# Second graph layer by pairs of chunks, with GpSimd taking the subtractions

### What does this kernel compute?

```python
def _L1_gnn_ref(x, adj):
    ...
    def _mobius_add(x, y):
        x2 = jnp.sum(x * x, axis=-1, keepdims=True)
        y2 = jnp.sum(y * y, axis=-1, keepdims=True)
        xy = jnp.sum(x * y, axis=-1, keepdims=True)
        num = (1.0 + 2.0 * xy + y2) * x + (1.0 - x2) * y
        den = 1.0 + 2.0 * xy + x2 * y2
        return num / jnp.maximum(den, EPS)
    ...
    def _logmap(y, x):
        u = _mobius_add(-x, y)
        un = jnp.clip(jnp.linalg.norm(u, axis=-1, keepdims=True), EPS, 1.0 - 1e-05)
        return 2.0 / _lambda_x(x) * jnp.arctanh(un) * (u / un)
    ...
    mask = adj > 0
    logs = jax.vmap(lambda xi: _logmap(x, xi))(x)
    v = jnp.sum(jnp.where(mask[..., None], logs, 0.0), axis=1)
    return _expmap(v, x)

# reference()
h = jnp.maximum(_layernorm(x, axis=-1), 0.0)
x = x + _L1_gnn_ref(h, adj)
```

### What does the change do?

Two neighbouring chunks form a batch. Steps whose operands are all in SBUF (GpSimd's multiplication, masking and subtraction, ScalarE's activations except the relu, VectorE's product of weights) take both chunks in one instruction of 1024 columns. Steps that touch PSUM, and the relu between two of them, stay at 512 columns. Every ring has a depth of its own, 4, 6 or 8 chunks. GpSimd takes all subtractions but the last batch's; the last batch's multiplication, subtraction and masking are VectorE's. The lags between steps count batches now. TensorE's order of products, sums and transposes is changed accordingly.

```diff
 ALPHA = 0.2
-R = 6
-W_LAG, LO_LAG, SUM_LAG = 4, 6, 7
+R = {"dist": 8, "prod": 4, "inv_s": 8, "atn": 4, "w": 4, "w_up": 6, "w_lo": 4}
+LOG_LAG, W_LAG, UP_LAG, LO_LAG, SUM_LAG = 2, 3, 4, 5, 6
...
+NB = NCH // 2
+BATCHES = [CHUNKS[2 * b] + CHUNKS[2 * b + 1] for b in range(NB)]
...
-        ring = {n: [carve(CH) for _ in range(R)] for n in
-                ("dist", "prod", "inv_s", "atn", "w", "w_up", "w_lo")}
+        rings = {n: carve(R[n] * CH) for n in R}
...
+        def one(n, c):
+
+            return rings[n][:, c % R[n] * CH:(c % R[n] + 1) * CH]
+
+        def two(n, b):
+
+            r = 2 * b % R[n]
+            return rings[n][:, r * CH:(r + 2) * CH]
...
-            for c in range(NCH + W_LAG):
-                if c < NCH:
-                    pool.wait_ge(S["invs_ready"], c + 1)
-                    nc.gpsimd.tensor_tensor(ring["dist"][c % R], ring["dist"][c % R], ring["inv_s"][c % R],
-                                            ALU.mult).then_inc(S["un_ready"], 1)
-                if W_LAG <= c < NCH - LATE + W_LAG:
-                    b = c - W_LAG
+            for p in range(1, NB + UP_LAG):
+                b = p - 1
+                if b < NB - 1:
+                    pool.wait_ge(S["invs_ready"], b + 1)
+                    nc.gpsimd.tensor_tensor(two("dist", b), two("dist", b), two("inv_s", b), ALU.mult)\
+                        .then_inc(S["un_ready"], 1)
+                b = p - UP_LAG
+                if 0 <= b < NB - 1:
                     pool.wait_ge(S["w_ready"], b + 1)
-                    if b >= R:
-                        pool.wait_ge(S["sum1_done"], b - R + 1)
-                    for s, n, j, i in runs(CHUNKS[b], True):
-                        nc.gpsimd.tensor_tensor(ring["w_up"][b % R][:, s * P:(s + n) * P],
-                                                ring["w"][b % R][:, s * P:(s + n) * P],
+                    if b >= R["w_up"] // 2:
+                        pool.wait_ge(S["sum1_done"], 2 * b + 2 - R["w_up"])
+                    for s, n, j, i in runs(BATCHES[b], True):
+                        nc.gpsimd.tensor_tensor(two("w_up", b)[:, s * P:(s + n) * P], two("w", b)[:, s * P:(s + n) * P],
                                                 mask8[:, j, i * P:(i + n) * P], ALU.mult).then_inc(S["wup_ready"], 1)
-                if 1 <= c <= NCH and not on_vector(c - 1):
-                    b = c - 1
+                b = p - LOG_LAG
+                if 0 <= b < NB - 1:
                     pool.wait_ge(S["ln_ready"], b + 1)
-                    nc.gpsimd.tensor_tensor(ring["atn"][b % R], ring["atn"][b % R], ring["dist"][b % R],
-                                            ALU.subtract).then_inc(S["atn_ready"], 1)
+                    nc.gpsimd.tensor_tensor(two("atn", b), two("atn", b), two("dist", b), ALU.subtract)\
+                        .then_inc(S["atn_ready"], 1)
 
             pool.wait_ge(S["coef_x"], 1)
             nc.gpsimd.tensor_tensor(sq, h_feat, over_features(stat(13)), ALU.mult).then_inc(S["along_x"], 1)
 
         wup_count = [0]
-        for ch in CHUNKS:
-            wup_count.append(wup_count[-1] + len(runs(ch, True)))
+        for b in range(NB):
+            wup_count.append(wup_count[-1] + len(runs(BATCHES[b], True)))
...
+            def pair(p, k):
+
+                distance(2 * p, 2 * k)
+                act.wait_ge(S["w_ready"], p - 3)
+                log_plus(p - LOG_LAG, (k - LOG_LAG) % 4)
+                log_minus(p - LOG_LAG, (k - LOG_LAG) % 4)
+                distance(2 * p + 1, 2 * k + 1)
+                inverse_root(p, k)
 
...
+            with act.Fori(4, NB - NB % 4, 4) as p0:
+                for k in range(4):
+                    pair(p0 + k, k)
+            for p in range(NB - NB % 4, NB):
+                pair(p, p % 4)
+            for p in range(NB, NB + LOG_LAG):
+                act.wait_ge(S["w_ready"], p - 3)
+                log_plus(p - LOG_LAG, (p - LOG_LAG) % 4)
+                log_minus(p - LOG_LAG, (p - LOG_LAG) % 4)
...
+            def turn_weights(c):
+
+                pe.wait_ge(S["w_ready"], c // 2 + 1)
+                if c >= 2:
+                    pe.wait_ge(S["wlo_ready"], c - 1)
+                last = None
+                for s, (j, i) in enumerate(CHUNKS[c]):
+                    if i != j:
+                        last = nc.tensor.transpose(ps[:, 2 + c % 2, s * P:(s + 1) * P],
+                                                   one("w", c)[:, s * P:(s + 1) * P], idf[:, :])
+                if last is None:
+                    pe.sem_inc(S["wt_ready"], 1)
+                else:
+                    last.then_inc(S["wt_ready"], 1)
+
+            for p in range(NB + SUM_LAG):
+                for h in range(2):
+                    if p >= SUM_LAG:
+                        sums(2 * (p - SUM_LAG) + h)
+                    if h == 0 and p + 1 < NB:
+                        gram(2 * p + 2)
+                    if UP_LAG <= p < NB + UP_LAG:
+                        turn_weights(2 * (p - UP_LAG) + h)
+                if p + 1 < NB:
+                    gram(2 * p + 3)
...
+            def hold(c):
+
+                v.wait_ge(S["gram_ready"], c + 1)
+                for s, n, j, i in runs(CHUNKS[c], True):
+                    last = dve.scalar_tensor_tensor(held[c % 2][:, s * P:(s + n) * P], b_row[:, i * P:(i + n) * P],
+                                                    st[:, 6, j:j + 1], ps[:, c % 2, s * P:(s + n) * P],
+                                                    ALU.mult, ALU.max)
+                last.then_inc(S["held_ready"], 1)
+
+            def differ(c):
+
+                v.wait_ge(S["held_ready"], c + 1)
+                dve.scalar_tensor_tensor(one("dist", c), held[c % 2], -KAPPA, ps[:, c % 2, :], ALU.mult, ALU.add)\
+                    .then_inc(S["diff_ready"], 1)
+
+            def multiply(c):
+
+                v.wait_ge(S["dist_ready"], c + 1)
+                dve.scalar_tensor_tensor(one("prod", c), one("dist", c), DMIN, ps[:, c % 2, :], ALU.add, ALU.mult)\
+                    .then_inc(S["p_ready"], 1)
+
+            def weights(b):
+
+                if b < NB - 1:
+                    v.wait_ge(S["atn_ready"], b + 1)
+                if b >= R["w"] // 2:
+                    v.wait_ge(S["wup_ready"], wup_count[b - R["w"] // 2 + 1])
+                    v.wait_ge(S["wt_ready"], 2 * b + 2 - R["w"])
+                dve.tensor_tensor(two("w", b), two("atn", b), two("inv_s", b), ALU.mult).then_inc(S["w_ready"], 1)
+
+            for p in range(NB + LO_LAG):
+                if p < NB:
+                    hold(2 * p)
+                    differ(2 * p)
+                if p >= LO_LAG:
+                    lower(2 * (p - LO_LAG))
+                if p < NB:
+                    hold(2 * p + 1)
+                    multiply(2 * p)
+                    differ(2 * p + 1)
+                if p >= LO_LAG:
+                    lower(2 * (p - LO_LAG) + 1)
+                if p < NB:
+                    multiply(2 * p + 1)
+                if W_LAG <= p < NB + W_LAG - 1:
+                    weights(p - W_LAG)
+                b = NB - 1
+                if p == NB:
+                    v.wait_ge(S["invs_ready"], NB)
+                    dve.tensor_tensor(two("dist", b), two("dist", b), two("inv_s", b), ALU.mult)\
+                        .then_inc(S["un_ready"], 1)
+                if p == NB + 2:
+                    v.wait_ge(S["ln_ready"], NB)
+                    step(dve.tensor_tensor(two("atn", b), two("atn", b), two("dist", b), ALU.subtract))
+                    weights(b)
+                    v.wait_ge(S["w_ready"], NB)
+                    v.wait_ge(S["sum1_done"], 2 * b + 2 - R["w_up"])
+                    for s, n, j, i in runs(BATCHES[b], True):
+                        last = dve.tensor_tensor(two("w_up", b)[:, s * P:(s + n) * P], two("w", b)[:, s * P:(s + n) * P],
                                                  mask8[:, j, i * P:(i + n) * P], ALU.mult)
                     last.then_inc(S["wup_late"], 1)
```

More of the change, by code:

```diff
@@ L58 @@
 H_MAX = 8.1
[L59 to L65, removed]
 def runs(chunk, diagonal):
@@ L362, in _, with inverse_root @@
             to_operand(3, 0)
-            def inverse_root(c, slot):
-                act.wait_ge(S["p_ready"], c + 1)
-                nc.scalar.activation(ring["prod"][slot], ring["prod"][slot], ACT.Ln, bias=eps_col[:, 0:1])\
+            def inverse_root(b, k):
+                act.wait_ge(S["p_ready"], 2 * b + 2)
+                nc.scalar.activation(two("prod", k), two("prod", k), ACT.Ln, bias=eps_col[:, 0:1])\
                     .then_inc(S["lift_ready"], 1)
-                act.wait_ge(S["lift_ready"], c + 1)
-                nc.scalar.activation(ring["inv_s"][slot], ring["prod"][slot], ACT.Exp,
-                                     scale=-0.5).then_inc(S["invs_ready"], 1)
@@ L372, in log_plus @@
-            def log_plus(b, slot):
+                act.wait_ge(S["lift_ready"], b + 1)
```

(70 more changed lines are left out.)

### What did one profiled run look like?

One profiled execution on the slowest core, in us unless ns is written; L12 is line 12 of the kernel. 1 busy time (PEld: TensorE's weight loads), 2 busy tenths in 40 slices (PEclk: granted clock), 3 DMA queues, 4 the chain that ended last, 5 costly groups with the idle time before them and its releaser, 6 DMA issues.

```text
span 574.6 us, 5985 instructions
## 1 busy us (share of the span) xinstructions
PE 438.2 (76%) x2203; PEld 207.2 (36%) x2208; DVE 384.8 (67%) x549; ACT 282.6 (49%) x365; POOL 182.5 (32%) x153
## 2 busy tenths in 40 slices
PE   0478889999999996678878778670190489999977
PEld 0221222233333335135545455460180312222667
DVE  6768884011101055699999999978849999677555
ACT  0475865622221013787766777722119794555210
POOL 5350553500000003398998898820000000000000
PEclk9995999999999998678999999996556679999989
DMA  5994000000000000000000000000000000000001
GB/s 176 427 420 193 2 0 1 0 1 0 1 0 1 0 1 0 2 1 0 1 0 1 0 2 0 1 0 1 0 1 0 0 0 1 2 0 2 1 1 37
DMA packets 7482, 18.35 MB, mean 32 GB/s; under 512 B 5280, under 2 KB 5408, under 8 KB 5408
## 3 DMA queue, kind: packets, MB, share of 16 engines
q1 hardware_dynamic: 7456, 18.00, 8.0%
HBM read 17.47 MB, written 0.52 MB: 31 GB/s over the span
## 4 chain that ended last, share of the span: by engine, by line
PE 47%; DVE 21%; POOL 16%; ACT 10%; issue 4%; DMA 1%; another core or an unknown queue 0%; ACTq 0%; DVEq 0%; POOLq 0%
PE ps L574 20%; POOL big L255 7%; POOL big L247 5%; PE ps L778 4%; PE ps L836 4%; ACT big L430 4%; POOL big L261 4%; DVE rowmax L938 2%; PE ps L547 2%; PE ps L782 2%; PE ps L769 2%; PE ps L503 2%; DVE ps L1165 2%; PE ps L537 1%; PE ps L742 1%
## 5 line engine op out<-in xcount | busy, mean ns | idle before, releaser
L574 PE MATMUL ps<-big,ht 128*64 128x512 f32 x384 | 84.3, 594 | 0.0
L674 PE MATMUL ps<-big,feat 128*66 128x128 f32 (+3 forms) x368 | 61.1, 315 | 0.0
L503 PE MATMUL ps<-idf,feat 128*64 128x128 f32 (+1 forms) x64 | 12.2, 356 | 53.6 <-DVE feat L889 25.6
L674 PEld LDWEIGHTS ps<-big,feat 128*66 128x66 f32 x368 | 44.4, 139 | 23.6 <-issue 15.9
L247 POOL TENSOR_TENSOR big<-big 128x512 f32<-128x512 f32 x34 | 44.4, 1305 | 24.9 <-ACT big L369 24.9
L957 DVE TENSOR_TENSOR ht<-ps,st 128x512 f32<-128x512 f32 x6 | 4.1, 691 | 69.6 <-PE ps L587 69.6
L439 ACT ACTIVATE big<-ps,st 128x1024 f32<-128x1024 f32 x32 | 35.6, 1113 | 29.2 <-PE ps L769 29.2
L255 POOL TENSOR_TENSOR big<-big,mask 128x512 f32<-128x512 f32 (+3 forms) x39 | 49.1, 1269 | 0.0
L663 PE MATMUL ps<-big 128*128 128x512 f32 (+3 forms) x92 | 44.0, 585 | 6.6 <-DVE big L1061 6.1
L1057 DVE TENSOR_TENSOR big<-big 128x512 f32<-128x512 f32 x34 | 46.9, 1378 | 0.3
L1165 DVE SCALAR_TENSOR_TENSOR ps<-big,st 128x1024 f32<-128x1024 f32 x32 | 41.3, 1292 | 8.2 <-ACT big L439 7.3
(11 more groups left out here) (232 smaller groups left out, 804.1 us busy)
## 6 DMA issues: line engine op xcount, KB each, us to landing
big<-in_adj_t SPq DMA_DIRECT2D x16, 1024.0 KB, 20.5
xs<-in_x SPq DMA_DIRECT2D x1, 512.0 KB, 4.2
out<-xs SPq DMA_DIRECT2D x4, 128.0 KB, 2.0
idf<-in_ident SPq DMA_DIRECT2D x1, 64.0 KB, 3.8
w_sb<-in_w SPq DMA_DIRECT2D x1, 32.0 KB, 2.3
bias_sb<-in_bias SPq DMA_DIRECT2D x1, 32.0 KB, 4.3
sel_sb<-in_sel SPq DMA_DIRECT2D x1, 2.0 KB, 2.4
wkq<-in_w_k SPq DMA_DIRECT2D x1, 2.0 KB, 2.2
```

The lines of the kernel that those rows point to most:

```text
L574: last = nc.tensor.matmul(ps[h * D:(h + 1) * D, 6 + n % 2, :], src, attn[:, j, c * CH:(c + 1) * CH], start=(j == 0), stop=(j == T - 1))
L674: return nc.tensor.matmul(ps[0:AUG, bank, (i % TC) * P:(i % TC + k) * P], src, w, start=first, stop=True, skip_group_check=True)
```

### How fast was the old version?

| | before |
|---|---|
| time, median of 3 runs | 574.83 us (569.59 to 577.1) |
| the profiled execution's own time | 576.69 us |
| its span | 574.6 us |
| TensorE busy | 438.2 us (76%) |
| VectorE busy | 384.8 us (67%) |
| ScalarE busy | 282.6 us (49%) |
| GpSimd busy | 182.5 us (32%) |
| chain that ended last, by engine | TensorE 47%, VectorE 21%, GpSimd 16%, ScalarE 10% |

### Did it help?

Change in run time: -0.42%.

The kernel after takes 572.59 us (median of 20 runs), the kernel before 575.88 us (median of 20 runs on the same chips). Over all these runs the ratio is 0.9958, with a 95% interval of 0.9937 to 0.9978. The change makes the kernel faster, by 0.4%: clear of no change, but well within 2%.

The account below looks back on a forecast made before the run. The prediction took VectorE to bound the second layer before and GpSimd after. Its terms, -4 us for steady pairs, +3 for the start and +3 for the tail, gave about +2 us: 577 us, 8 times in 10 between 566 and 590.

Parts of the forecast that it names:

- no change beyond 2%: Whole kernel: the time stays within 2% of the kernel before, chance 0.54; faster by over 2% 0.20, slower 0.26.
- VectorE limits before: Second layer before the change: VectorE does not rest, busy 103.47 of 104 us, with 8.64 us a pair of chunks.
- VectorE and GpSimd take turns on SBUF by whole instructions: Second layer, steps on SBUF alone: one engine waits out the other's whole instruction; VectorE's product of weights takes 1.68 us.
- A pair gains about 0.3 us: 13 steady pairs give 4 us.: Steady part of the second layer: each pair of chunks, 8.64 us before, gets about 0.3 us shorter, -4 us in all.
- GpSimd's 8.3 us a pair: GpSimd after the change: 7.3 us of steps, 1.2 if it waits out the product, with splits about 8.3 us a pair.
- The bottleneck goes from VectorE to GpSimd.: Second layer after the change: GpSimd limits at 7.3 to 8.5 us a pair, VectorE needing 5.8 to 8.3.
- A first pair needs two chunks before GpSimd starts (about 3 us): Start of the second layer: GpSimd must wait for two chunks instead of one, which loses about 3 us.
- The last pair's chain ... some 5 us, part of it covered: End of the second layer: roughly eight steps each grow by 0.55 us or somewhat more, counted as +3 us.
- The strongest case for slower: Second layer: the wide product always waits a whole GpSimd step and the engines wait on each other, 9.2 us a pair, 589 us.

### Why was the prediction wrong?

The prediction was 577 us, 2 us slower, within 566 to 590 us, with "no change beyond 2%" as the likeliest case. Measured were 572.6 against 575.9 us, 0.4% faster: inside the range, but on the other side. The forecast was a sum of three terms: -4 us for 13 steady pairs, +3 for the start, +3 for the tail. In the profiles they are -8.9 us (the last 26 of the 34 chunks on their way through PSUM), -5.3 (the first eight) and +12.3. All three were off, two of them against the third, so that the time came within 5 us is luck. The main cause of the outcome is this: the subtractions that leave VectorE gain more than the whole change does, and the tail of the layer gives most of it back. With the subtractions moved alone, all else as before, the kernel took 568.6 us, ratio 0.9873. With the wide steps and their lags, but a subtraction in four left on VectorE, it took 577.3 us, ratio 1.0020. All together gave 0.9958, with the tail (from VectorE's last step on products in PSUM to the end of the layer's sums) grown from 16.9 to 29.1 us.

- **VectorE limits before.** Right. It was busy for 117.14 of the 117.70 us from 253.6 to 371.3 us, and moving its subtractions alone took the chunks' passage through PSUM from 139.5 to 129.0 us. Busy time holds waits for SBUF here, and the chain that ended last ran through GpSimd's steps for 82% of the stretch from 260 to 371 us; that GpSimd got more work and the kernel became faster is what shows VectorE's list to be the limit.
- **VectorE and GpSimd take turns on SBUF by whole instructions.** Right. A wide product on VectorE (1.28 us without a wait) that starts inside a GpSimd step of 2.36 us ends 1.08 us after that step's end.
- **"A pair gains about 0.3 us: 13 steady pairs give 4 us."** This is the first step that failed. A pair gained 0.77 us (8.64 to 7.87) by the starts of a repeated step, and the last 13 pairs gained 8.9 us in all on their way through PSUM. The term that was mis-sized is GpSimd's 8.3 us a pair, taken as the time of a pair, which charged GpSimd for waiting out VectorE's product and for splits. In the trace its three steps took 2.36 + 2.02 + 2.36 = 6.7 us, and the product falls into the 1.0 us in which GpSimd waits for ScalarE.
- **"The bottleneck goes from VectorE to GpSimd."** Wrong for the change, where neither is full (95.66 and 87.57 of 102.40 us): in nearly every pair VectorE waits 0.3 to 0.5 us for a relu that stands behind two wide logarithms on ScalarE, and its product waits out GpSimd's subtraction. It is right for the subtractions moved alone, where GpSimd was busy for 89.00 of 89.00 us.
- **"A first pair needs two chunks before GpSimd starts (about 3 us)" lost.** Wrong in sign. The first eight chunks passed PSUM in 22.9 us instead of 28.2. GpSimd does start later (its first multiplication at 238.0 us, before the change at 236.3), but no wait on these chunks' way through PSUM ends with it. By the traces 2.1 us of the gain come in the first six chunks (16.6 us instead of 18.8), where VectorE waits for ScalarE's relu: ScalarE's first logarithm stands ahead of the sixth chunk's relu, at 243.8 us, where before it stood ahead of the third's, at 238.8. The other 3.2 us come in chunks seven and eight, in which VectorE had two products and a subtraction before (1.73, 1.46 and 1.48 us) and has none now. That is in part work put off; how much of it comes back in the tail was not measured.
- **"The last pair's chain ... some 5 us, part of it covered": +3 us.** The mechanism named was too small a part. The tail grew by 12.3 us. If the parts add up, 2.1 us of this come with the moved subtractions (19.0 us with them alone). Another 4.5 us come from one order on VectorE: it masked the last batch's weights, 2.9 us, ahead of the transposed weights that TensorE stood waiting for, and with these first the tail was 24.6 us and the kernel 568.4 us. The last 5.6 us, from 19.0 to 24.6, were not taken apart by a run. That they are TensorE's sums, put off by lags that count pairs (12 chunks behind instead of 7), is argued and not shown: at the last PSUM step TensorE has 24.54 us of matmuls left against 13.72 before, in the kernel with the better order it is busy for 22.71 of the 24.6 us, and its last group there is 42 sums in 6.03 us, where before the change it was 30 in 4.50. What is shown is that fewer sums alone do not help while VectorE's order stands: without the sums by the transposed weights of eight chunks the kernel took 572.8 us.
- **The strongest case for slower, 9.2 us a pair, since the product always waits out a GpSimd step.** The 9.2 us did not come: a pair took 7.87. The wait behind a GpSimd step was there nearly each time (the product took 2.24 us on average, 1.28 us without a wait), but once a pair, not once a chunk.

### What carries over to other kernels?

When a change moves work between engines and widens steps at once, price the move alone first; here one line of it was worth 1.3%, and the whole 0.4%. Here the wide steps with lags counted in batches gained 3.7 us, nearly all at the start, on top of the moved subtractions, and lost 10.1 us in the tail, so count the work left on each engine when the last input has passed. In the tail, order an engine's list by who waits for it: masking what TensorE waited for ahead of what it needed later was worth 4.2 us.

### What did the runs show of the hardware?

- Work taken off TensorE can come back as a lower clock. With the sums by the transposed weights of eight chunks left out, TensorE idled for 4.01 us in the tail, its granted clock was 0.50 from 378 to 381 us behind that and 0.76 on average from 374 to 388 us, and the last 42 sums took 6.92 us of the chain. In the kernel with all sums and VectorE's better order, at clock 1.00, they took 5.87 us.
- The turns cost GpSimd too, and where in its order the product falls decides how much. The masking took 1.54 us for 512 columns where VectorE's product ran into it, and 2.02 us for 1024 where the product ran in GpSimd's idle time instead; 512 columns of this form take 1.10 us in layer one, where VectorE has no product of weights.
- Two wide VectorE steps on SBUF in a row each wait behind a GpSimd step: 3.41 and 3.25 us in the kernel that kept a wide subtraction on VectorE, where one takes 1.28 us without a wait. GpSimd's multiplication between them took 3.17 us instead of 2.36, so the turn went to and fro.
